# Reordering a state-space turn on four engines and moving the expert-row gathers one tile ahead

**Profiler page.** One profiled execution on the slowest core, in us unless ns is written; L12 is line 12 of the kernel. 1 busy time (PEld: TensorE's weight loads), 2 busy tenths in 40 slices (PEclk: granted clock), 3 DMA queues, 4 the chain that ended last, 5 costly groups with the idle time before them and its releaser, 6 DMA issues.

```text
span 827.8 us, 9077 instructions
## 1 busy us (share of the span) xinstructions
PE 610.8 (74%) x3028; PEld 446.6 (54%) x3028; DVE 465.5 (56%) x973; ACT 292.7 (35%) x911; POOL 264.7 (32%) x305
## 2 busy tenths in 40 slices
PE   2997998871565747546679494949498789998996
PEld 1553776650343435333357272727276668887885
DVE  5556454638852541466473848475768436665444
ACT  2643453421242423233544443535356522111110
POOL 1219035567421213542515151515101035650000
PEclk9997998965686968758689696968699999999999
DMA  8500243431399966200103040303000000000000
GB/s 322 211 1 0 86 150 138 135 93 27 122 288 292 296 182 238 82 25 25 45 7 51 0 50 3 45 6 42 10 1 1 1 0 1 1 1 27 1 1 25
DMA packets 26735, 62.80 MB, mean 76 GB/s; under 512 B 5828, under 2 KB 9202, under 8 KB 26113
## 3 DMA queue, kind: packets, MB, share of 16 engines
q1 hardware_dynamic: 17984, 41.23, 15.7%
q0 software_dynamic: 8704, 21.00, 10.2%
HBM read 48.56 MB, written 17.83 MB: 80 GB/s over the span
## 4 chain that ended last, share of the span: by engine, by line
PE 41%; DVE 17%; issue 15%; DMA 13%; POOL 8%; ACT 6%; SPq 0%; POOLq 0%; DVEq 0%; ACTq 0%
PE bank L1097 37%; POOL arena L412 4%; DMA arena<-in_usc 4%; DMA arena<-expert_out,arena 4%; DVE arena L953 3%; ACT arena L610 2%; DMA arena<-in_dsc 2%; POOL arena L425 2%; POOL expert_in L385 1%; DVE arena L995 1%; DMA arena<-in_gsc 1%; PE bank L1326 1%; ACT arena L653 1%; DMA arena<-in_wmod 1%; DMA expert_out<-arena 1%
## 5 line engine op out<-in xcount | busy, mean ns | idle before, releaser
L1097 PE MATMUL bank<-arena 128*128 128x128 f32 (+9 forms) x1784 | 406.1, 413 | 88.5 <-ACT arena L653 53.7
L1097 PEld LDWEIGHTS bank<-arena 128*128 128x128 f32 (+4 forms) x1784 | 265.6, 198 | 186.5 <-issue 130.7
L385 POOL DMA_INDIRECT expert_in<-arena x64 | 64.4, 1006 | 63.5 <-DVE arena L849 46.1
L412 POOL DMA_INDIRECT arena<-expert_out,arena x64 | 72.8, 1138 | 18.7 <-issue 18.0
L708 ACT ACTIVATE arena<-bank 128x512 f32<-128x512 f32 x32 | 19.2, 599 | 112.4 <-PE bank L1097 112.4
L425 POOL TENSOR_TENSOR arena<-arena 128x1024 f32<-128x1024 f32 x8 | 18.7, 2336 | 120.8 <-ACT arena L653 120.8
L951 DVE TENSOR_SCALAR arena<-arena 128x256 f32<-128x256 f32 x8 | 2.8, 353 | 91.1 <-DMA arena<-expert_out,arena 91.1
L1078 DVE TENSOR_TENSOR arena<-arena,bank 128x512 f32<-128x512 f32 x32 | 22.0, 686 | 56.1 <-ACT arena L708 56.1
L450 ACT ACTIVATE arena<-arena 128x1 f32<-128x1 f32 (+3 forms) x42 | 12.7, 302 | 110.5 <-DVE arena L968 67.3
L1097 PE MATMUL bank<-h_hi,gu_hi 128*128 128x512 f32 x128 | 50.9, 397 | 0.5 <-ACT arena L711 0.5
L1097 PE MATMUL bank<-h_low,gu_hi 128*128 128x512 f32 x128 | 50.5, 394 | 0.0
(11 more groups left out here) (198 smaller groups left out, 1026.0 us busy)
## 6 DMA issues: line engine op xcount, KB each, us to landing
arena<-in_wgu SPq DMA_DIRECT2D x32, 384.0 KB, 6.2
arena<-in_wd SPq DMA_DIRECT2D x32, 192.0 KB, 11.1
expert_in<-arena SPq DMA_DIRECT2D x1, 4096.0 KB, 23.6
arena<-expert_in POOLq DMA_DIRECT2D x16, 256.0 KB, 8.1
expert_out<-arena POOLq DMA_DIRECT2D x16, 256.0 KB, 7.5
arena<-in_w SPq DMA_DIRECT2D x1, 2048.0 KB, 9.4
arena<-in_wmod SPq DMA_DIRECT2D x1, 1536.0 KB, 14.8
arena<-in_w_in SPq DMA_DIRECT2D x1, 1288.0 KB, 8.8
```

What stands on the lines that cost most here:

```text
L385: pool.indirect_dma_start(xin, bass.IndirectOffsetOnAxis(scatter8[:, t, k:k + 1], 0), h[:, t, :], None, bounds_check=SLOTS - 1, oob_is_err ...
L412: pool.indirect_dma_start(gath[t % 2][:, k, :], None, yex, bass.IndirectOffsetOnAxis(gather8[:, t, k:k + 1], 0), bounds_check=SLOTS - 1, o ...
L1097: return pe.matmul(o, lhsT, rhs, start=start, stop=stop, **kw)
```

**Timings so far.**

| | us |
|---|---|
| time, median of 3 runs | 825.76 (825.39 to 829.33) |
| profiled execution, its own time | 829.76 |
| its span in the trace | 827.8 |
| TensorE / VectorE busy over the span | 610.8 / 465.5 |
| ScalarE / GpSimd busy over the span | 292.7 / 264.7 |
| state loop, 93 to 180: TensorE / VectorE busy of 87.00 | 72.22 / 46.10, granted clock 0.87 |
| attention loop, 330 to 594: TensorE / VectorE busy of 264.00 | 174.54 / 160.83, granted clock 0.78 |

**Reference program.**

```python
h = layernorm(x) * (1 + ca) + sa
x = x + ga * mamba3(h)          # layer 0: chunked state-space scan, 8 heads of 64, state 128
h = layernorm(x) * (1 + cb) + sb
x = x + gb * moe(h)             # layer 0: 64 experts, top 8, 64 slots per expert
h = layernorm(x) * (1 + ca1) + sa1
x = x + ga1 * window_attn(h)    # layer 1: 16 heads of 128, one key head, window 64
h = layernorm(x) * (1 + cb1) + sb1
x = x + gb1 * mlp_nvfp4(h)      # layer 1: gelu(gate) * up, 4-bit weights, width 2048

# mamba3, per chunk of a tile
y = (C B^T * L) x  +  (C state) * exp(cumsum)  +  D * x     # L: decay matrix, exp(segsum(dA))
u = u + (y * silu(z)) @ out_proj

# moe
w, sel = top_k(softmax(h @ gate.T), 8)     # then a slot for each (token, expert), rows scattered
y[token] += expert_out[slot] * w           # eight rows gathered per token and summed
```

**Modification.** On TensorE a turn opens with the decay rows of tile s+1 (`cs_rows`), ahead of the transposes of the normalised rows of tile s-2; the routing logits follow the state products; the D-term and the block products of tile s come ahead of the output product of tile s-1. ScalarE scales the state product (`yo_s`) ahead of copying the transposed `yT`. VectorE takes the new state first and `y` of tile s ahead of the residual of tile s-1. GpSimd issues the gathers of tile 2 after the first squares, and those of tile t+3, not t+2, after the rotation of tile t. No operation is added or taken away.

```diff
@@ -423,10 +423,12 @@
                 if t >= 1:
                     pool.wait_ge(rope_dve, 2 * t)
                 pool.tensor_tensor(tmp[:, 0:NH // 2, :], qk[:, 0:NH // 2, :], qk[:, 0:NH // 2, :], ALU.mult).then_inc(sq_pool, 1)
+                if t == 0:
+                    gather(2)
                 pool.wait_ge(qn_ready, t + 1)
                 pool.tensor_tensor(tmp[:, :, 64:96], qk[:, :, 0:32], under(rope_s[:, t, 32:64], NH + 1), ALU.mult).then_inc(rope_pool, 1)
-                if t + 2 < T:
-                    gather(t + 2)
+                if t + 3 < T:
+                    gather(t + 3)
 
             for i in range(NT):
                 pool.wait_ge(w_hi_ready, i + 1)
@@ -536,12 +538,6 @@
                 if 0 <= s - 2:
                     act.wait_ge(lmax_ready, s - 1)
                     act.activation(prob[:, s - 2, :], prob[:, s - 2, :], ACT.Exp).then_inc(exp_ready, 1)
-                if 0 <= s - 1 < T:
-                    t = s - 1
-                    act.wait_ge(yT_mm, t + 1)
-                    if t >= 2:
-                        act.wait_ge(o_mm, t - 1)
-                    act.activation(yT[:, t % 2, :], bank[6][:, :], ACT.Copy).then_inc(yT_ready, 1)
                 if 1 <= s < T:
                     act.wait_ge(Yo_mm, s)
                     if s >= 2:
@@ -549,6 +545,12 @@
                     for i in range(H):
                         ins = act.activation(yo_s[:, i * HD:(i + 1) * HD], bank[4][:, i * HD:(i + 1) * HD], ACT.Copy, scale=ecs[:, s, i:i + 1])
                     ins.then_inc(yo_ready, 1)
+                if 0 <= s - 1 < T:
+                    t = s - 1
+                    act.wait_ge(yT_mm, t + 1)
+                    if t >= 2:
+                        act.wait_ge(o_mm, t - 1)
+                    act.activation(yT[:, t % 2, :], bank[6][:, :], ACT.Copy).then_inc(yT_ready, 1)
                 if 0 <= s - 1 < T:
                     act.wait_ge(var_ready, 1 + T + s)
                     rsqrt(rstd[2][:, s - 1:s], mv[2][:, s - 1, 1:2], 1.0, eps5, rstd_ready)
@@ -854,22 +856,14 @@
             make_M(0)
             dve.wait_ge(decs_ready, 3)
             for s in range(T + 2):
-                if 0 <= s - 2:
-                    less_maximum(s - 2)
                 if s < T - 1:
                     state_after(s)
                 if 0 <= s - 2:
-                    choose(s - 2)
+                    less_maximum(s - 2)
                 if s + 1 < T:
                     make_M(s + 1)
-
-                if 0 <= s - 1 < T:
-                    t = s - 1
-                    dve.wait_ge(o_mm, t + 1)
-                    dve.wait_ge(xh_ready, t + 1)
-                    dve.tensor_tensor(x[:, t, :], x[:, t, :], bank[7][:, 0:DM], ALU.add).then_inc(x1_ready, 1)
-                    dve.wait_ge(x1_ready, t + 1)
-                    moments(x[:, t, :], t, mv[2]).then_inc(var_ready, 1)
+                if 0 <= s - 2:
+                    choose(s - 2)
 
                 if s < T:
                     dve.wait_ge(Yd_mm, s + 1)
@@ -883,10 +877,17 @@
 
                 if 0 <= s - 1 < T:
                     t = s - 1
+                    dve.wait_ge(o_mm, t + 1)
+                    dve.wait_ge(xh_ready, t + 1)
+                    dve.tensor_tensor(x[:, t, :], x[:, t, :], bank[7][:, 0:DM], ALU.add).then_inc(x1_ready, 1)
+                    dve.wait_ge(x1_ready, t + 1)
+                    moments(x[:, t, :], t, mv[2]).then_inc(var_ready, 1)
+                if 0 <= s - 2:
+                    place_rows(s - 2)
+                if 0 <= s - 1 < T:
+                    t = s - 1
                     dve.wait_ge(rstd_ready, 1 + T + t + 1)
                     normed(h[:, t, :], x[:, t, :], t, mv[2], rstd[2]).then_inc(h2_ready, 1)
-                if 0 <= s - 2:
-                    place_rows(s - 2)
 
             link(dve.tensor_tensor(eqk, prob, mask_b, ALU.mult))
             link(dve.tensor_reduce(rsum, eqk, AX, ALU.add))
@@ -1183,6 +1184,8 @@
             ins.then_inc(cols_mm, 1)
 
             for s in range(T + 2):
+                if s + 1 < T:
+                    cs_rows(s + 1)
                 if 0 <= s - 2:
                     t = s - 2
                     pe.wait_ge(h2_ready, t + 1)
@@ -1191,17 +1194,8 @@
                         ins = pe.transpose(bank[6][:, j * P:(j + 1) * P], h[:, t, j * P:(j + 1) * P], ident)
                     ins.then_inc(rowsT_mm, 1)
                 if s + 1 < T:
-                    cs_rows(s + 1)
                     pe.wait_ge(M_ready, s + 1)
                     mm(bank[2][:, 0:P], bT[:, s + 1, :], cT[:, s + 1, :]).then_inc(G_mm, 1)
-                if 0 <= s - 2:
-                    t = s - 2
-                    if t == 0:
-                        pe.wait_ge(ld_gate, 16)
-                    pe.wait_ge(rowsT_ready, 2 * T + 2 * t + 2)
-                    for j in range(KC):
-                        ins = mm(bank[6][:, 2 * P:2 * P + E], h2T[t % 2][:, j, :], gate_s[:, j, :], start=j == 0, stop=j == KC - 1)
-                    ins.then_inc(logits_mm, 1)
                 if s < T:
                     if s == 0:
                         pe.wait_ge(z_ready, T)
@@ -1217,6 +1211,19 @@
                         if s >= 2:
                             pe.wait_ge(yo_ready, s - 1)
                         mm(bank[4][:, :], cT[:, s, :], state[:, s % 2, :]).then_inc(Yo_mm, 1)
+                if 0 <= s - 2:
+                    t = s - 2
+                    if t == 0:
+                        pe.wait_ge(ld_gate, 16)
+                    pe.wait_ge(rowsT_ready, 2 * T + 2 * t + 2)
+                    for j in range(KC):
+                        ins = mm(bank[6][:, 2 * P:2 * P + E], h2T[t % 2][:, j, :], gate_s[:, j, :], start=j == 0, stop=j == KC - 1)
+                    ins.then_inc(logits_mm, 1)
+                if s < T:
+                    if s >= 1:
+                        pe.wait_ge(y_ready, s)
+                    pe.wait_ge(xD_ready, s + 1)
+                    mm(bank[3][:, :], ident, xD[s], start=True, stop=False, skip_group_check=True)
                 if 0 <= s - 1 < T:
                     t = s - 1
                     pe.wait_ge(y_ready, t + 1)
@@ -1226,8 +1233,11 @@
                         ins = pe.transpose(bank[6][:, j * P:(j + 1) * P], zs[:, t, j * P:(j + 1) * P], ident)
                     ins.then_inc(yT_mm, 1)
                 if s < T:
-                    pe.wait_ge(xD_ready, s + 1)
-                    mm(bank[3][:, :], ident, xD[s], start=True, stop=False, skip_group_check=True)
+                    pe.wait_ge(M_ready, s + 1)
+                    for i in range(H):
+                        ins = mm(bank[3][:, i * HD:(i + 1) * HD], Lm[:, s % 2, i * P:(i + 1) * P], xs[:, s, i * HD:(i + 1) * HD],
+                                 start=False, stop=True, skip_group_check=True)
+                    ins.then_inc(Yd_mm, 1)
                 if 0 <= s - 1 < T:
                     t = s - 1
                     if t == 0:
@@ -1238,12 +1248,6 @@
                     for j in range(4):
                         ins = mm(bank[7][:, 0:DM], yT[:, t % 2, j * P:(j + 1) * P], w_out_s[:, j, :], start=j == 0, stop=j == 3)
                     ins.then_inc(o_mm, 1)
-                if s < T:
-                    pe.wait_ge(M_ready, s + 1)
-                    for i in range(H):
-                        ins = mm(bank[3][:, i * HD:(i + 1) * HD], Lm[:, s % 2, i * P:(i + 1) * P], xs[:, s, i * HD:(i + 1) * HD],
-                                 start=False, stop=True, skip_group_check=True)
-                    ins.then_inc(Yd_mm, 1)
                 if 0 <= s - 2:
                     t = s - 2
                     pe.wait_ge(mask_ready, t + 1)
```

**Outcome.** Run time went down by 8.7%.

The kernel takes 755.76 us (median of 10 runs, 749.02 to 758.46) against 827.52 us for the kernel before (10 runs on the same chips): a ratio of 0.9128, 95% interval 0.9095 to 0.9160. The profiled execution took 757.6 us with a span of 755.5 us. The changed kernel's lines are one or two further down: L951 before is L952 here, L1191 is L1194.

What follows compares the result with a forecast made beforehand. The prediction held that the path in the state loop and attention tiles runs through waits that other work can cover: 825.8 - 56 (attention) - 10 (state loop) = about 760 us, range 745 to 775.

Steps and rivals of the forecast that it cites:

- The main cause: Attention tiles 3 to 7: gathers issued one tile earlier land a whole turn ahead, so 55.1 us of VectorE's waits go.
- the next scores: Attention turns: VectorE, released earlier, then meets the next scores and waits about 1 us per turn.
- tile 2, whose gathers now stand ahead of the first rotation on GpSimd: Attention, tile 2: a smaller gain of about 6 us out of its 8.7 us wait for gathered rows.
- The whole stretch: Eight attention tiles: estimated gain 55 - 5 + 6 = 56 us.
- TensorE's 1.8 us wait per turn for the normalised rows: State loop: next decays fill this wait, 12.5 us in seven turns; about 10 us taken as gain.
- the granted clock: TensorE in denser turns: a higher granted clock could add some gain; no size given.
- The block products ahead of the output product: State loop: this order releases VectorE's gating earlier; no separate size given.
- The feared way to a slower kernel: Attention: gathers covered an equally long TensorE or ScalarE limit, so nothing comes back there; 834 us, slower given 0.02.
- the later routing logits: State loop, within the slower case: later logits lengthen each state turn by about 1 us.
- the expert stage simply moves forward: Expert stage: it starts after the last scatter, so it all moves forward; no separate size given.

**Why the prediction was right.**

**The main cause.** Each attention turn ended with VectorE waiting about 11 us for gathered expert rows, because GpSimd began to issue a tile's eight gathers only behind the preceding tile's rotation. Issuing them one tile earlier removed those waits (91.1 us in eight before, 27.0 in two after) and shortened the turn from 42.3 to 31.2 us. With that part alone the kernel took 771.2 us against 825.0, so it carries about 54 of the 72 us; the state loop's part alone took 813.8 us, 11 more. The 7 us that are left lie inside the intervals of these times, and no run assigns them. In the kernel before, the order on GpSimd was this, with VectorE waiting for the rows until 540.52 us:

```profile
522.65 1.34 POOL L427 TENSOR_TENSOR arena<-arena 128x544 f32<-128x544 f32 x1 [9.09 <-DVE arena L1047]
524.14 1.84 POOL L412 DMA_INDIRECT arena<-expert_out,arena  x1
```

L427 is GpSimd's part of the rotation, which waited 9.09 us for VectorE's normalised q and k, and L412 the first of the eight gathers behind it.

**It is the lead and not the clock.** TensorE's granted clock in that turn also rose, from 0.82 to 0.95. Filling TensorE's idle time with products that nothing reads raised it to 0.92 with the gathers left where they were: the turn shortened by 1.6 us only, and VectorE still waited 90.0 us. So a higher clock gives little while the gathers end the turn; how much slower the shorter turn would be at the old clock was not measured. Moving the gathers 9 to 10 us earlier within the same turn, fetching no tile further ahead, gave 774.3 us against 827.4, with turns of 31.6 us at a clock of 1.00 and one of 32.8 at 0.95; a whole tile ahead the turn was 31.2 us at 0.95. So that lead is nearly enough. In its place VectorE waited 18.0 us in six turns for GpSimd's delayed rotation, and the times of the two ways (ratios 0.9359 and 0.934) cannot be told apart. The Trainium skill (Perfetto Trace Analysis, section "DMA Instruction — SWDGE (GPSIMD)") states that for such an instruction the profiler's end is the end of descriptor generation, not the arrival of the data. The trace of the kernel before agrees: in the turn of these rows the last gather's row ended at 535.8 us and VectorE was released at 540.5.

**What replaced the wait.** The prediction put about 1 us per turn on the next scores. It is 1.9 us in a late turn (1.60 and 0.32 ahead of the maxima) and 17.3 us over seven turns, one of which waited 5.4 us before its first maxima; so that term was about half of what it should be, or less. The late turn still lost 11.1 us, nearly the 11.4 of its wait for rows, because other waits shrank with it: the normalisation of q and k waited 1.89 us for ScalarE before and 0.63 after, the sums of the weights 1.26 and 0.85. For tile 2, whose gathers now stand ahead of the first rotation on GpSimd, 6 us were predicted; from the first gather to the first maxima the time fell from 57.8 to 52.6 us (383.2 less 325.4, 363.9 less 311.3), 5.2 us. The whole stretch gave 59.8 us where 56 were forecast.

**The state loop: right direction, terms missing.** The prediction held that the next decays would fill TensorE's 1.8 us wait per turn for the normalised rows, 10 us in all. The stretch up to the last scatter lost 16.6 us and the turn 3.0. The wait itself gave less than was put down for it: only five of the eight turns that had it have next decays to form. There 8.9 us of waits went, while the three that remain grew from 5.6 to 7.3 us in all. The missing term is the granted clock, which the prediction only named as a possible extra: it was 0.87 in the turn with the wait and 1.00 without. With four useless products in TensorE's wait, and every order as before, the turn fell from 13.3 to 11.8 us, so about 1.5 of the 3.0 us come with the clock alone. With the decays moved first and nothing else the turn is 10.8 us: another 1.0 us from using the wait for needed work. In device time the filled waits alone gave 6 us (821.4 against 827.4), the decays first 7 (817.6 against 825.0) and the whole state part 11 (813.8 against 825.0).

What ends this stretch is GpSimd, which issues the 64 scatters. Their starts, and how long and how often GpSimd waited for VectorE's slots, first before, then after:

```profile
L385 POOL DMA_INDIRECT expert_in<-arena x64: 972/974/1380, 114.3 to 210.1; - x64
...
  DVE arena L849: 46.1, 7
```

```profile
L385 POOL DMA_INDIRECT expert_in<-arena x64: 971/973/1317, 109.5 to 193.3; - x64
...
  DVE arena L851: 28.0, 3
```

Of these waits 31.1 us before and 25.9 us after stand ahead of the first scatter. So the first scatter came 4.8 us earlier, and the waits among the others fell from 15.0 to 2.1 us; slower scatters took back 1.1 us, which gives the 16.6. In the changed kernel the scatters stand almost back to back, mostly 1.28 us from start to start. At this rate of scatters a still shorter turn on TensorE could bring the first of them forward and take out the last 2.1 us, and no more.

**The block products ahead of the output product** were said to release VectorE earlier. All orders beyond the decays together bring 0.4 us per turn (10.76 to 10.38) and 3.8 us of time (817.6 to 813.8), which the intervals do not tell from nothing; which of them does it was not separated. VectorE's waits for the block products did not shrink: 4.4 us in seven before, 5.8 in seven after, where VectorE also comes to them earlier in its own order.

**What did not happen.** The feared way to a slower kernel, that the gathers covered a TensorE or ScalarE limit of the same length, is not what the traces show: the waits for scores that came up are 17.3 us against 63.8 us removed. The state turn did not get longer with the later routing logits in it. That the expert stage simply moves forward held to 2.5 us in the changed kernel's trace (115.7 us against 113.2), and fully with the state part alone. The eight traces put that stage, which no run changed, between 110.4 and 115.7 us, so 2.5 us is within their spread.

**How the total came out.** 760 us were predicted and 755.8 measured. That is closer than the terms: in the traces the attention stretch gave 3.8 us and the state loop 6.6 us more than was put down for them, and 4.1 us of this were lost again in the expert stage and the last block, which the sum left alone.

**What to carry to other kernels.**

An asynchronous fetch whose issue itself takes ten microseconds, as these eight gathers do, belongs ahead of the work that the issuing engine has to wait for, if its buffer is free by then: compare the time from the last thing that its buffer needs to its consumer with the time from first issue to landing, and move it only as far as that asks. When a wait on the engine that bounds a loop is removed, price the clock separately, by filling the wait with work that nothing reads, and only there: in an attention turn without the wait the same filling cost 8.6 us (36.3 against 27.7). Then look which engine ends the stretch now; here it is GpSimd with its scatters. Where two parts of a change lie in different stages, running each alone and reading stage landmarks shows whether they add up.

**What the runs showed of the hardware that was not expected.**

Idle gaps of 1.77 us per 13.3 us turn went with a mean granted clock of 0.87 in the state loop, that is, TensorE at its lower level (1.2 GHz) for part of the turn. The group of 28 products right behind the gap took 6.40 us, against 4.77 when the gap was filled and the clock stayed at 1.00 (2.4 GHz). Not every gap did so: with only the gathers moved, the group behind one gap of 1.77 us took 4.77 us and that behind a later one, of 1.78 us, took 6.40. Useless work in the gaps made the kernel faster by 0.66% (interval 0.33 to 0.98%).
